# Projecting q from raw rows in the opening, and a written-out order for TensorE

## What was changed

The opening multiplies the raw, transposed rows of x by wq for all four groups, takes the row mean out behind it (with the column sums of wq, made by a matmul with minus ones) and scales by the inverse deviation with bq added, the last two on VectorE. The transposed rows and the second half of wq are sent from ScalarE's DMA queue at the start, bq as 128 equal rows behind them. Keys of group 0 are spread and turned for four chunks first, the other twelve later as side units. Two projections of q of 1.5 us leave the side units; three turns of keys, and turns of q that start from rows, are among them. GpSimd now makes the normalised rows and the later values. TensorE's list is a string of 237 pieces (S a score half, P a chunk weighed, X a side unit or projection), with up to three halves in a row and the last X at chunk 58.

```diff
-WARM = (34, 6, 6, 18)
+WARM = (9, 18)
+UNITS = [("keys", 1), ("keys", 2), ("turn_h", 0), ("turn_h", 1), ("turn_q", 0), ("turn_q", 1), ("keys", 3)]\
+    + FC1_UNITS[:3] + [("tops",)] + FC1_UNITS[3:] + [("turn_x", 0), ("turn_x", 1)] + FC2_UNITS
+EARLIEST = {("keys", 1): 1, ("keys", 2): 3, ("turn_h", 0): 5, ("tops",): 13}
+PE_ORDER = (
+    "SSSSPSXSSPSSPXSSPSSPXSSPSXSSPXSSPPSSSXPXSSPXSSSPPXSSSXPSSXPXSSSXP"
+    "SSPPXSSPSSXPSSXPSSSPXSSPSSXPXSSSPXSSPXSSPPSXSSPXSSSXPSXPSSSXP"
+    "PSSPSSXPSSXSPSSXSPPSSSPXSSSPXSSPXSSPPSSSXPXSSSXPSSXPSSXPSSXP"
+    "SSPPSSSXPXSSPSSXSPPSSXSSPSSXPSSPSSXPSXSPSSPSSPSSPPP"
+)
...
             sp.dma_start(x_in[:, 0, :], x_rows[0]).then_inc(x_loaded[0], 16)
-            sp.dma_start(wq_sb[:, :, :], wq_t).then_inc(wq_loaded, 16)
-            sp.dma_start(bq_sb[:, :], bq_row).then_inc(bq_loaded, 16)
+            sp.dma_start(wq_sb[:, 0, :], wq_t[:, 0, :]).then_inc(wq_loaded[0], 16)
...
-            sp.dma_start(xT[:, :, :], x_cols.rearrange("h p n -> p h n")).then_inc(late_loaded, 16)
...
+            act.dma_start(xT[:, :, rows_of(0)], x_cols[:, :, rows_of(0)].rearrange("h p n -> p h n")).then_inc(x0_cols_loaded, 16)
+            act.dma_start(wq_sb[:, 1, :], wq_t[:, 1, :]).then_inc(wq_loaded[1], 16)
+            act.dma_start(xT[:, :, P:ROWS], x_cols[:, :, P:ROWS].rearrange("h p n -> p h n")).then_inc(x_cols_loaded, 16)
+            act.dma_start(bq_bc, bq_rows).then_inc(bq_loaded, 16)
...
+            pool.tensor_scalar(spread_keys(0, REST_KEYS), row_part(0, REST_KEYS), 1.0, 0.0, ALU.mult, ALU.add)\
+                .then_inc(key_hi_spread[1], 1)
+            round_weights(0)
...
+            normalise_rows(hn, GROUPS, hn_ready)
+            for g in range(1, GROUPS):
+                pool.wait_ge(q_rows_ready, g)
+                pool.tensor_copy(values[:, g, :, 0:HD].rearrange("p (c h) d -> p h c d", h=EH),
+                                 q_rows[:, g, :].rearrange("p (h d c) -> p h c d", h=EH, d=HD)).then_inc(values_ready, 1)
+                square(g)
...
+            def centre_first():
+                dve.wait_ge(raw_in_psum, 1)
+                dve.wait_ge(w_sum_saved, 1)
+                dve.scalar_tensor_tensor(out=raw_ps[0], in0=minus_w_sum, scalar=ln_mv[:, 0, 0:1], in1=raw_ps[0],
+                                         op0=ALU.mult, op1=ALU.add).then_inc(first_centred, 1)
...
+            dve.wait_ge(bq_loaded, 16)
+            scaled(q0_hi[:, :, :].rearrange(rows_by_place, h=EH), by_place).then_inc(q0_hi_ready, 1)
+            scaled(values[:, 0, :, 0:HD].rearrange(rows_by_place, h=EH), by_place).then_inc(values_ready, 1)
...
+            dve.tensor_copy(spread_keys(1, FIRST_KEYS), row_part(1, FIRST_KEYS)).then_inc(key_lo_spread[0], 1)
...
+            keep_warm(bank[4], WARM[0])
+            pe.wait_ge(minus_ones_ready, 1)
+            pe.wait_ge(x0_cols_loaded, 16)
+            raw(0)
+            for k in range(EH):
+                mm = pe.matmul(w_sum_ps, minus_ones, wq_sb[:, k, :], start=(k == 0), stop=(k == EH - 1))
+            mm.then_inc(w_sum_in_psum, 1)
+            pe.wait_ge(x_cols_loaded, 16)
+            for g in range(1, GROUPS):
+                raw(g)
+            pe.wait_ge(ident_ready, 2)
...
+            turn_keys0(0).then_inc(key_bank_turned, 1)
+            pe.wait_ge(query_hi_spread, 1)
+            pe.wait_ge(query_lo_spread, 1)
+            turn_queries0(0)
+            pe.wait_ge(own_diag_ready, 1)
+            head_tops(0, 1, top0_ps).then_inc(tops_in_psum, 1)
+            pe.wait_ge(query_hi_spread, 2)
+            pe.wait_ge(query_lo_spread, 2)
+            turn_queries0(1)
```

More of the change, by code:

```diff
@@ L44, with run_of @@
 NEWTON = 3
-TURN_X, PROJECT_Q, ROWS_Q, TURN_H, TOP, FC1, FC2 = 0, 2, 4, 6, 8, 9, 9 + EH * FC
-SIDE = FC2 + EH * FC
-PROJECT_FROM = 4
-FIRST_SIDE = 2
-def pe_order():
-    steps = [(range(0, 2), False, range(0), False)]
-    for t in range(CHUNKS):
-        steps.append((range(min(2 * t + 2, HALVES), min(2 * t + 4, HALVES)), True, range(t, t + 1), False))
+FC1_UNITS = [("fc1", f, k) for f in range(FC) for k in range(EH)]
+FC2_UNITS = [("fc2", h, f) for h in range(EH) for f in range(FC)]
+UNITS = [("keys", 1), ("keys", 2), ("turn_h", 0), ("turn_h", 1), ("turn_q", 0), ("turn_q", 1), ("keys", 3)]\
+    + FC1_UNITS[:3] + [("tops",)] + FC1_UNITS[3:] + [("turn_x", 0), ("turn_x", 1)] + FC2_UNITS
+EARLIEST = {("keys", 1): 1, ("keys", 2): 3, ("turn_h", 0): 5, ("tops",): 13}
+SIDE = len(UNITS)
+INDEX = {unit: n for n, unit in enumerate(UNITS)}
+PROJECT_FROM = 4
+PE_ORDER = (
[4 more added lines that the diff above has]
+)
+def pe_order():
+    steps, half, t, at = [], 0, 0, 0
+    def run_of(what):
+        nonlocal at
+        first = at
+        while PE_ORDER[at:at + 1] == what:
+            at += 1
+        return at - first
+    while at < len(PE_ORDER):
+        halves, before, chunks = run_of("S"), PE_ORDER[at] == "X", 0
+        at += before
+        chunks = run_of("P")
+        behind = bool(chunks) and PE_ORDER[at:at + 1] == "X"
+        at += behind
+        steps.append((range(half, half + halves), before, range(t, t + chunks), behind))
+        half, t = half + halves, t + chunks
+    assert half == HALVES and t == CHUNKS
     return steps
@@ L69, in side_order @@
             g, c = divmod(weighed - 1, CH)
-            if not wanted or weighed <= FIRST_SIDE or weighed - 1 >= CHUNKS - 1 or (c < 1 and g) or c > CH - 2:
+            if not wanted or not 0 < weighed < CHUNKS or (c < 1 and g) or c > CH - 2:
                 continue
@@ L82 @@
 SIDE_PLACES = side_order()
-SIDE_AT = {unit: weighed for unit, weighed, _ in SIDE_PLACES.values() if unit in range(SIDE)}
+SIDE_AT = {unit: weighed for unit, weighed, _ in SIDE_PLACES.values() if unit in INDEX}
 SCORED_AT = {unit: half for unit, _, half in SIDE_PLACES.values()}
@@ L86 @@
 SIDES_BEFORE_PROJECT = [ORDER_OF_SIDES.index(("project", g)) - g for g in range(GROUPS - 1)]
-HEAD_OF_SIDE = [(SIDE_AT[n] - 1) // CH for n in range(SIDE)]
+HEAD_OF_SIDE = [SIDE_AT[unit] // CH for unit in UNITS]
 WEIGHED_BEFORE = {n: chunks.start for halves, _, chunks, _ in STEPS for n in halves}
@@ L179, in build_program @@
         attn_T = sb("attn_T", [P, EH, P])
-        y_tanh = [x_in[:, 2 * b:2 * b + 2, :].rearrange("p g e -> p (g e)") for b in range(2)]
-        y = [xn[:, 2 * b:2 * b + 2, :].rearrange("p g e -> p (g e)") for b in range(2)]
+        minus_ones = attn[:, 0, :]
+        minus_w_sum = acc_T[:, 0:EMB]
+        bq_bc = attn_T[:, :, :].rearrange("p h n -> p (h n)")
+        y_tanh = [y_tanh_sb[:, b, :] for b in range(2)]
+        y = [y_sb[:, b, :] for b in range(2)]
         s_cols = hT[:, :, :].rearrange("p h n -> p (h n)").rearrange("p (g h n) -> p g h n", h=EH, n=P)
@@ L211, in build_program @@
         x_loaded = [sem(f"x_loaded{g}") for g in range(GROUPS)]
-        wq_loaded = sem("wq_loaded")
+        wq_loaded = [sem(f"wq_loaded{k}") for k in range(EH)]
         cols_loaded = sem("cols_loaded")
@@ L320, in s_place, with spread_keys, spread_queries, row_part @@
             return acc_ps[g % 2][:, h * P:(h + 1) * P] if g < GROUPS - 1 else bank[h][:, 0:P]
-        query_bank = [bank[4], acc_ps[0]]
-        key_bank = [bank[5], acc_ps[1], acc_ps[0], acc_ps[1]]
-        x0_ps, q0_ps, top0_ps = bank[0][:, 0:EH * P], bank[1][:, 0:EMB], bank[3][:, 0:P]
+        query_bank = [bank[4], bank[5]]
+        key_bank = [bank[2], acc_ps[1], acc_ps[1], acc_ps[1]]
+        raw_ps = [bank[0][:, 0:EMB], acc_ps[0][:, 0:EMB], acc_ps[0][:, EMB:2 * EMB], acc_ps[1][:, 0:EMB]]
+        w_sum_ps, top0_ps = bank[1][:, 0:EMB], bank[3][:, 0:P]
+        FIRST_KEYS, REST_KEYS = slice(0, 4), slice(4, CH)
+        def spread_keys(part, which):
+            return key_rows[:, which, :, part, :]
+        def spread_queries(part, half):
+            return query_rows[:, half * CH // 2:(half + 1) * CH // 2, part, :, :]
+        def row_part(part, which):
+            n = which.stop - which.start
+            return (q0_hi, q0_lo)[part][:, which, :].bitcast(F32).unsqueeze(2).to_broadcast([P, n, 2 * COPIES, HD])
         @block.sync
@@ L424, in _ @@
-            for h in range(EH):
[L425 to L431, removed]
+            for half in range(2):
+                pool.tensor_scalar(spread_queries(0, half), q0_hi[:, half * CH // 2:(half + 1) * CH // 2, :].bitcast(F32).unsqueeze(2)
+                                   .to_broadcast([P, CH // 2, 2, HD]), 1.0, 0.0, ALU.mult, ALU.add).then_inc(query_hi_spread, 1)
@@ new lines, in _, with normalise_rows @@
+            pool.wait_ge(own_diag_ready, 1)
+            pool.tensor_scalar(spread_keys(0, REST_KEYS), row_part(0, REST_KEYS), 1.0, 0.0, ALU.mult, ALU.add)\
+                .then_inc(key_hi_spread[1], 1)
+            round_weights(0)
+            def normalise_rows(dst, first, done):
+                for g in range(GROUPS):
+                    pool.tensor_scalar(dst[:, g, :], x_in[:, g, :], ln_mv[:, g, 0:1], ln_rstd[:, first + g:first + g + 1],
```

(185 more changed lines are left out.)

325 lines of the change are left out of this document (133 added, 192 removed).

## The program it belongs to

```python
def _layernorm(x, eps=1e-05):
    m = jnp.mean(x, axis=-1, keepdims=True)
    v = jnp.var(x, axis=-1, keepdims=True)
    return (x - m) / jnp.sqrt(v + eps)

def _L0_attn_ref(x, wq, bq, wu, bu):          # EMB 256, 16 heads
    b, s, emb = x.shape
    q = jnp.einsum('bse,oe->bso', x, wq) + bq
    qh = q.reshape(16, b, s, 16)               # a view: a head is a stretch of rows
    scores = jnp.einsum('hbqd,hbkd->hbqk', qh, qh) / math.sqrt(emb)
    out = jnp.einsum('hbqk,hbkd->hbqd', jax.nn.softmax(scores, axis=-1), qh)
    return jnp.einsum('bse,oe->bso', out.reshape(b, s, emb), wu) + bu

def _L0_ffn_ref(x, ...):                       # weights from integers and scales
    h = (x - mu) * jax.lax.rsqrt(var + 1e-05) * ln_gamma + ln_beta
    y = jax.nn.silu(h @ w1 + fc1_bias)         # w1 256 x 1024
    return x + 0.5 * (y @ w2 + fc2_bias)       # w2 1024 x 256

xn = _layernorm(x)                             # x 2 x 2048 x 256, float32
x = x + _L0_attn_ref(xn, ...) * jax.nn.silu(_L0_ffn_ref(xn, ...))
```

## The kernel as it stood

| | us |
|---|---|
| median of 3 runs | 175.25 |
| the profiled execution | 175.83 |
| its span on the slowest core (of 171.3 to 174.2) | 174.2 |
| TensorE busy | 156.9 (90%) |
| ScalarE busy | 142.3 (82%) |
| VectorE busy | 85.0 (49%) |
| GpSimd busy | 39.3 (23%) |

### Profiler output for the unedited kernel

The page is one execution under the profiler, slowest core; times in us unless marked ns, Lnnn a source line. Parts: engine busy times, 40 slices in busy tenths (PEclk is TensorE's granted clock), DMA queues, the critical chain, the costliest instruction groups (busy, mean ns, idle before and its releaser), DMA issues.

```text
span 174.2 us, 3285 instructions; the slowest of 8 cores (171.3 to 174.2 us)
## 1 busy us (share of the span) xinstructions
PE 156.9 (90%) x993; PEld 62.1 (36%) x993; DVE 85.0 (49%) x201; ACT 142.3 (82%) x145; POOL 39.3 (23%) x52
## 2 busy tenths in 40 slices
PE   5978889998799989999999999999999899888770
PEld 5957323332323322433332234333232233222160
DVE  1776617687843795244444942235667126200070
ACT  3033899778869999899999999899999999999700
POOL 4020000345670312144433130000100005840000
PEclk9996999999999999999999999999999999999997
DMA  5895000017999999990000000000000000030001
GB/s 113 215 326 197 4 0 0 0 39 136 120 125 111 117 131 110 112 98 2 0 0 4 0 2 2 0 4 0 0 4 0 0 0 0 6 90 0 0 9 38
DMA packets 9591, 9.21 MB, mean 53 GB/s; under 512 B 1121, under 2 KB 8802, under 8 KB 9314
## 3 DMA queue, kind: packets, MB, share of 16 engines
q1 hardware_dynamic: 9570, 8.94, 34.0%
HBM read 3.70 MB, written 0.52 MB: 24 GB/s over the span
## 4 chain that ended last, share of the span: by engine, by line
PE 64%; issue 12%; ACT 10%; DVE 10%; POOL 0%; DVEq 0%; ACTq 0%; POOLq 0%
PE accs L1091 24%; PE scores L1051 16%; ACT ring L518 10%; PE accs L1033 6%; PE accs L1043 6%; PE accs L928 4%; PE accs L1008 2%; PE accs L1107 1%; PE scores L928 1%; DVE own_diag L606 1%; PE accs L938 1%; DVE ln_rstd L580 1%; DVE ln_tmp L575 1%; DVE w_top L782 1%; DVE hn L585 1%
## 5 line engine op out<-in xcount | busy, mean ns | idle before, releaser
L518 ACT ACTIVATE ring<-scores,shift 128x1024 f32<-128x1024 f32 x128 | 133.4, 1128 | 10.3 <-PE scores L1051 9.5
L1091 PE MATMUL accs<-ring,values 128*32 128x512 f32 x512 | 68.2, 604 | 5.9 <-ACT ring L518 5.3
L1051 PE MATMUL scores<-queries,keys 64*128 64x512 f32 x256 | 47.6, 449 | 0.0
L1051 PEld LDWEIGHTS scores<-queries,keys 64*128 64x128 f32 x256 | 19.6, 186 | 52.7 <-issue 52.7
L710 DVE SCALAR_TENSOR_TENSOR u<-accs,s_quarter,u 128x512 f32<-128x512 f32 x16 | 12.0, 751 | 20.5 <-PE accs L1043 20.5
L1091 PEld LDWEIGHTS accs<-ring,values 128*32 128x32 f32 x512 | 10.5, 107 | 28.7 <-issue 28.4
L443 POOL TENSOR_SCALAR y_hi<-xn 128x512 fp32r<-128x512 f32 x8 | 4.9, 618 | 36.9 <-DVE xn L691 36.9
L682 DVE SCALAR_TENSOR_TENSOR y_pre<-accs,cols,y_pre 128x512 f32<-128x512 f32 x8 | 6.0, 750 | 12.0 <-PE accs L1033 12.0
L732 DVE STREAM_TRANSPOSE acc_T<-accs 128x256 f32<-128x256 f32 x8 | 3.1, 428 | 17.4 <-PE accs L1091 17.4
L445 POOL TENSOR_TENSOR y_lo<-xn,y_hi 128x512 fp32r<-128x512 f32 x8 | 10.4, 1298 | 1.2
L928 PE MATMUL accs<-ident 128*128 128x128 f32 x46 | 8.5, 364 | 1.9 <-POOL ident L393 1.9
(11 more groups left out here) (107 smaller groups left out, 125.7 us busy)
## 6 DMA issues: line engine op xcount, KB each, us to landing
w_int<-fc_q SPq DMA_DIRECT2D x2, 1024.0 KB, 9.5
keys<-q_hi SPq DMA_DIRECT2D x12, 128.0 KB, 6.7
keys<-q_lo SPq DMA_DIRECT2D x12, 128.0 KB, 7.9
queries<-q_hi SPq DMA_DIRECT2D x12, 64.0 KB, 6.6
queries<-q_lo SPq DMA_DIRECT2D x12, 64.0 KB, 7.9
x_in<-x_rows SPq DMA_DIRECT2D x4, 128.0 KB, 3.5
xT<-x_cols SPq DMA_DIRECT2D x1, 512.0 KB, 12.3
out_cols<-res SPq DMA_DIRECT2D x4, 128.0 KB, 1.8
```

Source lines behind the costliest of these rows:

```text
L518: act.activation(ring[:, n % RING, :], score_ps[n % SCORE_SLOTS], ACT.Exp, bias=0.0 if again else shift[:, g:g + 1], scale=SCALE).then_inc ...
L1051: mm = pe.matmul(target[:, b * QT:(b + 1) * QT], keys[half, g, c, :], queries[half, g, 4 * h:4 * h + 4, :].rearrange("p c n -> p (c n)"), ...
L1091: mm = pe.matmul(acc_ps[g % 2][q * VW:(q + 1) * VW, :], values[:, g, c, :], ring[:, (2 * t + q // 2) % RING, q % 2 * QT:(q % 2 + 1) * QT], ...
```

## Forecast, written ahead of the run

Bounds: a serial opening before the first exponential, then a stream paced by TensorE and ScalarE in turns. 175.25 us less 3.5 (opening) and 4 (stream) gave 167.75, say 167.8 us, range 164.8 to 171.3.

## Timing with the edit

The kernel now needs 5.2% more time.

The kernel became slower: 184.43 us (median of 4 runs, 183.59 to 194.44) against 175.18 us before, ratio 1.0518 with a 95% interval of 1.0467 to 1.0569. The profiled execution took 184.04 us; its page is of core 1.

The account below looks back on a forecast made before the run.

Parts of the forecast that it names:

- ScalarE's waits are the limit of the gain, and half of them come back: Stream of exponentials: ScalarE's own work stays, 8.1 us of its waits for scores bound the gain, 4 us expected back.
- the tail behind the last exponential: Stretch after the last exponential: claimed to keep its length, so no gain or loss there.
- an earlier split of q: Opening: norm and projection side by side, the split released probably by the load of bq at 9 to 9.5 us; 2 us saved.
- a smaller spread of keys: Opening: the key spread of 1.14 us shrinks to a quarter of its elements; 0.8 us saved.
- fewer transposes: Opening: fewer transposes stand before the first scores; 0.7 us saved.
- The other side that was named: Opening and early side units: bq as late as 11 us, GpSimd late, TensorE standing; about 178 us, chance of slower 0.05.

## Afterwards

### Why the prediction was wrong

**The main cause is the written-out order of TensorE's pieces, to which the lists of the other engines were not fitted.** With the old order put back alone, and the new opening and units kept, the kernel took 178.24 us instead of 184.04 us: 5.8 us of the 8.9 us that were lost. The prediction had expected this order to give 4 us. The order does most of its harm through waits that other lists can take away: with the string of pieces kept, and only some side units, the tanh, the later lengths of q and the padding moved, the kernel took 174.87 us, 9.2 us less.

**The step that failed: ScalarE's waits are the limit of the gain, and half of them come back.** ScalarE's waits for scores, 8.1 us in the stream of exponentials, were taken for slack that a better order could fill, and waits that the new order would make were put at nothing. In place of 4 us less, the stream became 9.6 us longer: from the first exponential to the last 145.3 us before and 154.9 us after, 7.3 us of it before the 33rd exponential (the first of group 1) and 2.3 us behind it.

Of the slack only one side was looked at. These are the whole stream of the kernel before and the stretch in which most side units run (PE busy, weight loads, DVE, ACT, POOL, then clock):

```profile
17.88:163.18 145.30, 138.12 (x884) 46.50 (x882) 71.39 (x148) 136.38 (x138) 36.16 (x41) 1.00 0.32 36
...
60.00:160.00 100.00, 96.44 (x616) 32.16 (x612) 46.46 (x80) 96.22 (x98) 23.22 (x27) 1.00 0.23 26
```

In the stream TensorE was idle for 7.2 us and ScalarE for 8.9 us; in the 100 us it was 3.6 us and 3.8 us. To gain 4 us, TensorE would have had to lose more than half of its idle time, and no order came near. From the 33rd exponential to the last it took 106.3 us before; 106.3 us with the old order behind the new opening; and 106.0 and 106.1 us in the two kernels that were mended further, one with the string, one without. Ahead of it, from the first to the 33rd, the string mended took 38.3 to 39.9 us over the eight cores, and the kernel before 38.8 to 39.0 us. Spreading the side units gave nothing that can be seen: after the change TensorE was busier from 140 to 160 us (19.38 instead of 18.07 us), but ScalarE less (18.72 instead of 19.80 us), while from 100 to 120 us it was the other way.

**What the order cost, first: ScalarE stood at the tanh.** A tanh waits for a side unit on TensorE and for VectorE behind it. Under the string these ended after ScalarE had reached the tanh: 5.5 us of waits in six places, none before. With the eight tanh moved two exponentials later, and nothing else, the kernel took 180.66 us, 3.4 us less; from the 33rd exponential to the last it went from 108.6 to 106.0 us. The prediction did not look at how far each engine ran ahead of the others under the new order.

**Second: early side units before their data, and the clock behind them.** This lies ahead of the 33rd exponential, where most of the loss is. TensorE's list is in order, so one unit without data holds all scores behind it. GpSimd makes hn, the normalised rows for the feed-forward, at about 1.3 us per group and ended at 30.1 us; TensorE waited 2.4 us. Later scores waited 2.6 us for keys that VectorE copied behind other work. The timelines of cores 1 and 0 of the kernel after, and their busy time behind the first stop:

```profile
30.36 1.09 PE L1109 MATMUL accs<-ident,hn 128*128 128x128 f32 x4 [2.37 <-POOL hn L462]
...
31.31 0.63 PE L1109 MATMUL accs<-ident,hn 128*128 128x128 f32 x4 [2.36 <-POOL hn L462]
```

```profile
30.00:35.00 5.00, 4.64 (x18) 1.70 (x18) 0.81 (x1) 2.12 (x2) 4.41 (x9) 0.50 0.00 0
...
30.00:35.00 5.00, 3.69 (x26) 1.86 (x26) 1.09 (x2) 2.85 (x4) 4.56 (x7) 1.00 0.00 0
```

Both stood as long. Core 1 (first line of each) then ran at the lower level, granted 0.50 or 1.2 GHz, and its transposes took 1.09 us; core 0 stayed at 2.4 GHz, with 0.63 us. Core 0's span is 178.1 us, the others' 180.0 to 182.5 us; from the first to the 33rd exponential it took 40.1 us, the others 43.8 to 46.3 us. That the fall of the clock adds 2 us or more is read from this comparison of cores; no run tried it alone, and core 0's second stop was also shorter (2.0 us instead of 2.6 to 2.8 us). With the old order put back alone the stop at hn stayed, but the stop at the keys was gone on all eight cores, and the clock was whole from 40 to 65 us; the stretch to the 33rd exponential took 40.5 to 42.5 us. The Trainium skill ("TensorE: Matmul & The Clock Gate", Part 1) says that an idle array runs at half its clock, 1.2 instead of 2.4 GHz; core 1 agrees, with 0.50. Why core 0 kept its clock behind an equal stop is not shown.

**Third: units, lengths and padding.** On top of the old order, turning q ahead of h (the transposed hn), taking the lengths of the later groups' q after that, and making the padding ahead of the last projection of transposes again brought 178.24 us to 172.92 us, 5.3 us. The three were moved together, so their shares are not told apart. Two waits went: ScalarE's 3.8 us behind the stop at hn, and 1.9 us of VectorE's wait for the last projection (2.43 to 0.56 us). The prediction had the tail behind the last exponential keep its length; after the change it grew from 11.0 to 11.9 us. The padding alone gave no clear gain (183.11 and 184.32 us), since under the string the gate (the silu of the feed-forward, which scales the attention's output) was late as well, and VectorE then waited 1.80 us for a store.

**The opening: right in kind, too large, and part of its sum came out by luck.** Forecast were 3.5 us: 2 us from an earlier split of q, 0.8 us from a smaller spread of keys, 0.7 us from fewer transposes. With the old order and the three things mended the kernel took 172.92 us, 2.3 us under before, and its first exponential started at 14.8 to 16.5 us over the cores instead of 15.8 to 17.9 us. The most mis-sized term is the earlier split: forecast 2 us, measured 0.6 us on the profiled cores (10.78 against 11.34 us), and 10.20 to 11.41 us against 10.67 to 11.37 us over all eight. Loads were the limit: bq, forecast at 9 to 9.5 us, landed at 9.5 to 11.2 us over the cores. On four of them the split followed not bq but the centring of q, ahead of which VectorE's list has the statistics of two later groups of rows; on the profiled core it stood 1.68 us for the second of them (rows of x took 6.0 us to land instead of 3.5 us).

From the split to the first exponential the profiled cores show 6.54 us before and 4.90 us after, 1.6 us where 1.5 us were forecast. The match is luck, because their clocks differ. Core 6 and core 0 of the kernel before, then core 1 of the kernel after, from the split to the first exponential:

```profile
11.34:17.88 6.54, 4.61 (x27) 3.68 (x25) 4.74 (x11) 2.77 (x4) 1.20 (x2) 0.76 0.66 213
...
10.67:15.84 5.17, 2.70 (x22) 2.36 (x22) 4.36 (x11) 2.67 (x5) 1.19 (x2) 1.00 0.93 295
...
10.78:15.68 4.90, 2.92 (x19) 1.89 (x17) 3.89 (x11) 2.64 (x6) 2.26 (x4) 1.00 0.94 294
```

At a granted clock of 1.00 on both sides it is 5.17 against 4.90 us, 0.3 us. The rest goes with the clock: in the kernel before the same work took 6.54 us at 0.76 and 5.17 us at 1.00. The spread itself shrank from 1.14 to 0.29 us, but it began 1.96 us behind the split instead of 1.19 us, as the operations ahead of it on VectorE took longer (0.67 instead of 0.42 us for the split, which now also scales and adds bq).

**The other side that was named** (bq as late as 11 us, late GpSimd, 178 us, chance 0.05) came true in part: bq landed at 11.0 to 11.2 us on three of eight cores, and TensorE stood 2.4 us at hn. It had neither the tanh nor the clock.

What stays open: the string with everything mended still costs 1.6 to 2.0 us more than the old order mended alike. Over the eight cores the stretch behind the last exponential took 11.6 to 12.3 us instead of 10.1 to 10.9 us; there VectorE waits 1.81 us for a store that the late gate held up. The rest is not explained. In both, TensorE still stood for the low part of h from GpSimd, 2.1 us with the string and 1.8 us with the old order, and the clock was below 1.00 from 40 to 50 us on six cores and on one; no run took this stop away.

### What to carry to other kernels

Before an order is judged by one engine's waits, add up the idle time of the other engine in the same stretch. While its work stays the same, an order cannot gain more than that, and here it was 7.2 us in the whole stream and 3.6 us in the 100 us with most side units. It is a bound and not a forecast: the best order gave 0.3 us from the 33rd exponential on. An in-order list must be held against the time at which each piece's data are ready, on all engines that stand between: a piece placed early stops everything behind it, and a piece placed late can end the chain behind the main loop. When several things change at once, put the order back alone: that told 5.8 us of the loss from the rest, and with three further things moved a gain of 2.3 us came to light under it. Before two cores' times are compared, look at the granted clock of both.

### What the runs showed of the hardware

The same normalising instruction (128x256, one tensor and two scalars per row) took 0.41 us on VectorE in the kernel before and 1.21 to 1.50 us (median 1.23) on GpSimd. The Trainium skill ("GPSIMD Engine Reference", 4.1 Engine selection) puts GpSimd at about half of VectorE's speed for two-input work and near line rate for one input; a factor of three was measured, and that decides here. The clock fell on some cores and not on others after a stop of the same length: behind the stop of 2.3 to 2.5 us at hn it was below 1.00 from 30 to 35 us on seven of eight cores after the change, on all eight with the old order put back alone, and on five of eight with the padding of transposes alone.
